# Attention stage: one burst of probabilities times values per head group, key blocks taken from the last to the first

**Profiler page.** The page is one execution under the profiler, slowest core; times in us unless marked ns, Lnnn a source line. Parts: engine busy times, 40 slices in busy tenths (PEclk is TensorE's granted clock), DMA queues, the critical chain, the costliest instruction groups (busy, mean ns, idle before and its releaser), DMA issues.

```text
span 579.7 us, 9680 instructions
## 1 busy us (share of the span) xinstructions
PE 519.0 (90%) x3308; PEld 378.6 (65%) x3308; DVE 412.6 (71%) x1224; ACT 265.5 (46%) x461; POOL 217.1 (37%) x235
## 2 busy tenths in 40 slices
PE   6989988998999999999899989897989998999793
PEld 3767876875555555655548878786747954554693
DVE  4988677358796797798756796968548737973681
ACT  4983242324665664676674334362213308820230
POOL 1244815421232232123244443636552641156064
PEclk9999998998999999999999999999999998979797
DMA  6143583615316216223425313232013130121210
GB/s 211 31 147 110 164 208 112 194 56 169 110 57 192 83 57 184 65 83 86 136 92 237 110 57 113 69 117 64 29 35 85 40 94 1 37 66 36 75 39 25
DMA packets 42208, 56.17 MB, mean 97 GB/s; under 512 B 5842, under 2 KB 22768, under 8 KB 41904
## 3 DMA queue, kind: packets, MB, share of 16 engines
q1 hardware_dynamic: 40112, 51.73, 29.4%
q0 software_dynamic: 2048, 3.83, 2.0%
HBM read 40.77 MB, written 15.07 MB: 96 GB/s over the span
## 4 chain that ended last, share of the span: by engine, by line
PE 56%; DVE 20%; issue 9%; ACT 7%; POOL 4%; DMA 3%; POOLq 0%; SPq 0%; DVEq 0%
PE ps L1190 6%; PE ps L1338 6%; PE ps L1307 6%; PE ps L1192 6%; PE ps L1191 6%; PE ps L1323 5%; PE ps L1424 5%; PE ps L1265 5%; PE ps L1461 4%; DVE xn L821 3%; DVE tile_max L925 2%; PE ps L1310 2%; POOL disp L568 1%; ACT sil L646 1%; POOL xs L540 1%
## 5 line engine op out<-in xcount | busy, mean ns | idle before, releaser
L925 DVE TENSOR_REDUCE tile_max<-ps 128x4 f32<-128x512 f32 x160 | 101.8, 682 | 22.8 <-PE ps L1307 14.2
L646 ACT ACTIVATE sil<-ps 128x512 f32<-128x512 f32 x72 | 43.0, 598 | 90.6 <-PE ps L1192 90.3
L663 ACT ACTIVATE arena_f<-ps 128x512 f32<-128x512 f32 x112 | 61.5, 601 | 26.4 <-PE ps L1323 26.0
L1461 PE MATMUL ps<-maskb,identb 128*128 128x512 bf16 x268 | 68.4, 411 | 5.2 <-ACT mgb L624 5.2
L1190 PE MATMUL ps<-xh,wuh 128*128 128x512 f32 x144 | 64.1, 445 | 9.6 <-DVE xd L912 6.8
L1323 PE MATMUL ps<-arena_r,krow 128*128 128x512 f32 x160 | 69.5, 447 | 1.3 <-issue 1.2
L1307 PE MATMUL ps<-arena_r,qrow 128*128 128x512 f32 x160 | 67.3, 432 | 3.1 <-DVE tile_max L925 2.9
L540 POOL TENSOR_TENSOR xs<-veps,mhalf 128x4 f32<-128x4 f32 x24 | 25.8, 1076 | 98.9 <-DVE veps L814 98.7
L1192 PE MATMUL ps<-xl,wuh 128*128 128x512 f32 x144 | 58.6, 407 | 0.0
L1191 PE MATMUL ps<-xh,wul 128*128 128x512 f32 x144 | 58.3, 405 | 0.0
L560 POOL TENSOR_SCALAR_AFFINE_SELECT arena_f<-arena_f 128x512 f32<-128x512 f32 x32 | 20.4, 638 | 88.4 <-ACT arena_f L663 88.4
(11 more groups left out here) (202 smaller groups left out, 1178.5 us busy)
## 6 DMA issues: line engine op xcount, KB each, us to landing
xf<-cw_rows SPq DMA_DIRECT2D x44, 256.0 KB, 3.7
cwb_own<-cw_rows SPq DMA_DIRECT2D x20, 256.0 KB, 3.8
arena_f<-in_w SPq DMA_DIRECT2D x2, 2048.0 KB, 10.0
qrow<-q_rows SPq DMA_DIRECT2D x16, 192.0 KB
arena_r<-k_rows SPq DMA_DIRECT2D x64, 48.0 KB
krow<-k_rows SPq DMA_DIRECT2D x16, 192.0 KB
arena_r<-q_rows SPq DMA_DIRECT2D x64, 48.0 KB
disp<-empty SPq DMA_DIRECT2D x2, 1056.0 KB, 9.1
```

The source lines that it names most:

```text
L646: sc.activation(sil[:, n % 2, :], GU[n % 2][:, 0, :], ACT.Silu).then_inc(silu_done, 1)
L663: sc.activation(pt[k][:, :, P * (t - k):P * (t - k) + P], src, ACT.Exp, scale=DH ** -0.5).then_inc(exp_done, 1)
L925: v.tensor_reduce(tile_max[g % 2][:, t, k, :], src, X, ALU.max).then_inc(max_done, 1)
L1461: pe.matmul(SL[0], identb[:, :], maskb[:, :].unsqueeze(1).broadcast_to([P, 4, P]), start=True, stop=True)
```

**Old kernel.**

| what | us |
|---|---|
| median of 3 runs | 579.4 (578.9 to 581.76) |
| the profiled execution's own time | 581.73 |
| its span | 579.7 |
| PE busy | 519.0 (90%) |
| DVE busy | 412.6 (71%) |
| ACT busy | 265.5 (46%) |
| POOL busy | 217.1 (37%) |
| row maxima, DVE, 160 of 128x512 | 101.8, 682 ns each |
| exponentials into `arena_f`, ACT, 112 of 128x512 | 61.5, 601 ns each |
| first scores, PE, 160 of 128x512 | 67.3, 432 ns each |
| second scores, PE, 160 of 128x512 | 69.5, 447 ns each |

**Computes.**

```python
def _L0_attn_ref(in_features, q_proj_weight, k_proj_weight, v_proj_weight, o_proj_weight):
    h = 16                                   # 16 heads of 8; in_features is (4, 512, 128)
    q, k, v = (_proj_heads(in_features, w, h) for w in (q_proj_weight, k_proj_weight, v_proj_weight))
    mask = jnp.triu(jnp.full((s, s), MASK_VAL), k=1)[None, None]
    scores = jnp.einsum('bhqd,bhkd->bhqk', q, k) / sqrt(d_k) + mask
    attn = jax.nn.softmax(scores, axis=-1)
    out = jnp.einsum('bhqk,bhkd->bhqd', attn, v)
    out = out.transpose(0, 2, 1, 3).reshape(b, s, -1)
    return jnp.einsum('bsv,mv->bsm', out, o_proj_weight)

x = x + 0.5 * _L0_ffn_ref(_layernorm(x), ...)    # 16 routed experts (4 of them per token) and a shared one
x = x + _L0_attn_ref(_layernorm(x), ...)         # the stage that the change touches
x = x + 0.5 * _L0_ffn_ref(_layernorm(x), ...)
x = x + 0.5 * _L1_ffn_ref(_layernorm(x), ...)    # 8 experts, one per token, capacity 256
x = x + _L1_attn_ref(_layernorm(x), ...)         # a gated linear recurrence over the sequence
x = x + 0.5 * _L1_ffn_ref(_layernorm(x), ...)
```

**Modification.** In each group the second scores are taken through the key blocks from the last (one unit) to the first (four units). The four `PV` calls of a group, until now two and two at steps 6 and 9 of the ten, all stand at step 9; the waits for the exponentials and the zeroed triangles of the whole group stand before the first. `pt[2]` and `pt[3]` get a second buffer for odd groups in `xd`, which the attention stage does not use otherwise; `pt[0]` and `pt[1]` keep one. ScalarE's copy of the finished bank stands three steps later in its list, behind exponentials of the next group.

```diff
--- before.py
+++ after.py
@@ -48,9 +48,8 @@
 
 
 Q_UNITS = [(t, k) for t in range(TB) for k in range(t + 1)]
-K_UNITS = [(k, t) for k in range(TB) for t in range(k, TB)]
+K_UNITS = [(k, t) for k in reversed(range(TB)) for t in range(k, TB)]
 UN = len(K_UNITS)
-K_LAST = [K_UNITS.index((k, TB - 1)) for k in range(TB)]
 K_DIAG = [K_UNITS.index((k, k)) for k in range(TB)]
 QR, MAX_ROW = 4 * 3 * DH, 96
 
@@ -123,9 +122,12 @@
         tile_max = [sb(f"tile_max{i}", [P, TB, TB, 4]) for i in range(2)]
         mpad = [sb(f"mpad{i}", [P, P]) for i in range(2)]
         mrow = [sb(f"mrow{i}", [P, P], F32R) for i in range(2)]
+        xd = sb("xd", [P, NT, ROW])
+        xd_flat = xd[:, :, :].rearrange("p t r -> p (t r)")
         pt_b = sb("pt_b", [P, 1536])
-        pt = [x.rearrange("p (h q) -> p h q", h=4) for x in
-              (arena_f[:, 0:2048], arena_f[:, 2048:3584], pt_b[:, 0:1024], pt_b[:, 1024:1536])]
+        pt = [[x.rearrange("p (h q) -> p h q", h=4) for x in
+               (arena_f[:, 0:2048], arena_f[:, 2048:3584], late[:, 0:1024], late[:, 1024:1536])]
+              for late in (pt_b, xd_flat)]
         pair = sb("pair", [P, 2048])
         ots = [pair[:, S * i:S * i + S] for i in range(2)]
         orec = sb("orec", [P, TB, 4])
@@ -137,12 +139,11 @@
         t4 = sb("t4", [P, 7, TB])
         ohb = sb("ohb", [P, NT, E1], BF16)
         idx_s, idx_t = sb("idx_s", [P, NT], U32), sb("idx_t", [P, NT], U32)
-        xd = sb("xd", [P, NT, ROW])
         xe = [sil[:, i, 0:CAP].rearrange("p (t d) -> p t d", d=P) for i in range(2)]
         dh, dl = ([x[i][:, 0:CAP] for i in range(2)] for x in (xh, xl))
         hT = [pair[:, 1024 * i:1024 * i + 1024].rearrange("p (c t) -> p c t", c=HC) for i in range(2)]
         ring0 = [act[:, i, :] for i in range(3)] + [pair[:, S * i:S * i + S] for i in range(4)] + \
-                [xd[:, :, :].rearrange("p t r -> p (t r)")[:, S * i:S * i + S] for i in range(2)]
+                [xd_flat[:, S * i:S * i + S] for i in range(2)]
         eo = [act[:, i // 4, P * (i % 4):P * (i % 4) + P] for i in range(EO_BUFS)]
         empty = sb("empty", [P, ROW])
 
@@ -359,10 +360,9 @@
                         slots.append(("P2", i - P_LAG))
                         plan_pe.append(("P2", 0, i - P_LAG))
                     g, n = divmod(i - V_LAG, UN)
-                    if i >= V_LAG and n in K_LAST[1::2]:
-                        k = K_LAST.index(n)
-                        plan_pe.append(("PV", 0, TB * g + k - 1))
-                        plan_pe.append(("PV", 0, TB * g + k))
+                    if i >= V_LAG and n == UN - 1:
+                        for k in range(TB):
+                            plan_pe.append(("PV", 0, TB * g + k))
             if key in ("m0", "m1"):
                 for e in range(-1, E1 + 1):
                     if e + 1 < E1:
@@ -556,7 +556,7 @@
                 if n not in K_DIAG:
                     return
                 pool.wait_ge(exp_done, j + 1)
-                d = pt[K_UNITS[n][0]][:, :, 0:P]
+                d = pt[g % 2][K_UNITS[n][0]][:, :, 0:P]
                 pool.affine_select(out=d, in_=d, compare_op=ALU.is_ge, fill=0.0, base=0,
                                    pattern=[[0, 4], [1, P]], channel_multiplier=-1).then_inc(tri_done, 1)
 
@@ -658,9 +658,10 @@
                 k, t = K_UNITS[n]
                 src = SL[slots.index(("P2", j)) % 6].rearrange("p (h q) -> p h q", h=4)
                 sc.wait_ge(p2_done, j + 1)
-                if g and n in K_DIAG:
-                    sc.wait_ge(pv_done, TB * (g - 1) + k + 1)
-                sc.activation(pt[k][:, :, P * (t - k):P * (t - k) + P], src, ACT.Exp,
+                reader = g - 1 if k < 2 else g - 2
+                if reader >= 0 and n in K_DIAG:
+                    sc.wait_ge(pv_done, TB * reader + k + 1)
+                sc.activation(pt[g % 2][k][:, :, P * (t - k):P * (t - k) + P], src, ACT.Exp,
                               scale=DH ** -0.5).then_inc(exp_done, 1)
 
             def besides(key, i):
@@ -771,8 +772,10 @@
                     if key == "at":
                         if 0 <= i - P_LAG < NU:
                             exp_unit(i - P_LAG)
-                        if i >= V_LAG and (i - V_LAG) % UN == UN - 1:
-                            sums((i - V_LAG) // UN)
+                        if i >= V_LAG + UN and (i - V_LAG) % UN == 2:
+                            sums((i - V_LAG) // UN - 1)
+                        if i == NU + V_LAG - 1:
+                            sums(NG - 1)
                 if key in ("m0", "m1"):
                     moe(int(key[1]))
 
@@ -1331,11 +1334,12 @@
                     pe.wait_ge(pv_read, g)
                 if k == 0 and hg == 0:
                     pe.wait_ge(misc_free, at["V", ST_AT, b] + 1)
-                pe.wait_ge(tri_done, TB * g + k + 1)
-                pe.wait_ge(exp_done, UN * g + K_LAST[k] + 1)
+                if k == 0:
+                    pe.wait_ge(tri_done, TB * g + TB)
+                    pe.wait_ge(exp_done, UN * g + UN)
                 for h in range(4):
                     r = 32 * h
-                    ins = pe.matmul(YB[r:r + 32, P * k:S], va[b % 2][:, k, 4 * hg + h, :], pt[k][:, h, :],
+                    ins = pe.matmul(YB[r:r + 32, P * k:S], va[b % 2][:, k, 4 * hg + h, :], pt[g % 2][k][:, h, :],
                                     start=(k == 0), stop=(k == TB - 1), tile_position=(0, r))
                 ins.then_inc(pv_done, 1)
```

**Outcome.** Run time went up by 1.5%.

| | before | changed |
|---|---|---|
| median | 580.58 us (578.9 to 582.6, 4 runs) | 590.03 us (586.6 to 592.89, 4 runs) |
| ratio, 95% interval | 1 | 1.0154 (1.0115 to 1.0193) |
| span of the profiled execution | 579.7 us | 588.1 us |
| start to the first first-score matmul | 123.5 us | 120.2 us |
| from there to the last first-score matmul (the middle) | 162.8 us | 166.4 us |

In the kernel before the last product starts at 299.3 us and ends at 299.6 us; the stretches here run to its end.

What follows compares the result with a forecast made beforehand. The prediction took TensorE's issue to bound the kernel between 150 and 285 us, and ScalarE's exponentials the last groups. Its terms, -4.6 + 1.1 + 1.0 = -2.5 us, gave 576.9 us, range 574.3 to 579.8.

Steps and rivals of the forecast that it cites:

- The saved switch: TensorE in mid-stage: one of two switches into and out of 32-column tiles goes; 0.35 us a group, 13 groups, -4.6 us.
- What VectorE and others lose in mid-stage: VectorE around the merged burst: too few first-score slots ahead, catch-up pause after a layer norm lost; +1 us over four groups.
- The end of the stage: Last groups, paced by ScalarE's exponentials: 2.28 us behind the last exponential, instead of 0.47 behind the last diagonal; +1.1 us.
- The strongest way to the other side: VectorE, up to 8.9 us of work a group plus 2 us starving per long burst, becomes the bound; 583 us.

**Why the prediction was wrong.**

The prediction was 576.9 us (574.3 to 579.8), 2.5 us faster; measured were 590.03 against 580.58 us, 9.5 us slower. Its sum was -4.6 us for saved switches of TensorE between 128-column and 32-column tiles, +1.0 us for VectorE in the heavy groups, +1.1 us at the end of the stage. The main cause of the outcome: TensorE's first burst of products, 1.64 us at step 6 of the ten steps of each group, was a pause in which other chains caught up. With it taken from there TensorE waited 16.4 us instead of 8.3 in the middle of the stage (from the first to the last first score), more than the saved switches gave back; and at the end of the stage, which grew from 13.4 to 19.2 us, the long burst fell onto the critical chain in full.

- **The saved switch: right in the chain, about half of it in the time.** I estimated a merged burst at 2.28 us instead of 1.64 + 0.79; it took 2.29 us, and one 0.43 us first score behind a burst went. That is 0.34 us in the chain, where I had 0.35. With only the seven groups merged that had slack, the middle of the stage shrank from 162.8 to 160.0 us, but only 1.4 us of this lie in the groups with a merged burst and between them, 0.2 us for each. The rest is the kernel before's own profile, which had a granted clock of 0.85 in one other group and a wait of 1.2 us for a late transfer in another, and the medians (577.7 against 579.5 us, ratio 0.9959 to 1.0033) show no clear gain. The Trainium skill ("TensorEngine Tiling (Array Packing)", Key Properties) says that changing the tiling mode drains TensorE; the 0.20 us more of the matmul behind a burst agree with that.
- **What VectorE and others lose in mid-stage: the step that failed.** I allowed 1.0 us, for row maxima in four groups with a layer norm, and took TensorE as the bound of all the rest. TensorE's waits in the middle grew from 8.3 to 16.4 us, and the middle by 3.6 us instead of shrinking by 3.6, though a burst of 1.64 us had moved from it to behind the last first score. The loss is tied to six groups: with only these merged the middle took 171.0 us, 8.2 us more than before (some 1.6 us of it by a fall of the granted clock behind a wait). Five of them are those in which VectorE had at most 1.2 us idle of 10 to 12 (the layer norms of two batches, and the next stage's layer norm and router, which I had not counted); in the sixth TensorE reached the second scores 2.2 us before their row of maxima had come through the DMA, and the first burst had covered that way.
- **It is mostly the place, and less the length.** My first reading of the result blamed the long burst itself. With the burst of 12 groups split again, but at steps 9 and 12, the middle stayed at 166.0 us (changed kernel: 166.4), and TensorE's waits in it at 14.2 us: 5.9 of the 8.1 us by which they had grown come with the place, 2.2 us with the length. I explain the place so, from the schedule: steps are counted in units of TensorE's work, so a chain put between steps 2 and 8 (maxima, their transpose, ScalarE's copy, the DMA to the second scores; transposed outputs, VectorE's normalising, the PSUM bank that the next transposes need) had 1.64 us less for itself when that work left. The row of maxima took 1.8 to 1.9 us through the DMA in 14 of the 16 groups of the kernel before, and 2.5 and 4.9 us in the other two. The Trainium skill ("DMA: Bandwidth & Descriptors", Anatomy of one DMA — SWDGE (gpsimd) path) gives about 2.0 us as the fixed cost of a DMA that GpSimd issues; this one is issued by SyncE, and its 1.8 us are near to that.
- **Neither the reversed order nor the late copy, in the middle.** Merging alone, in the old order, gave a middle of 166.9 us; the changed kernel with the copy back in its old place had one of 166.3 us. VectorE's maxima are a part of it: with the maxima halved in both kernels the changed one still had a middle 3.5 us longer, 2.9 us of it in one group (a wait for operands of 3.0 us instead of 1.4, and a fall of the clock behind it), while its slow loss in the groups behind that fell from 4.0 to 2.3 us. How much each of the other chains has in each group stays open, and moving the burst back to step 6 by longer lags (604.2 us) could not show it, since TensorE waited 8.8 us for the loads of the first scores there.
- **The end of the stage: the second term that was mis-sized.** I allowed 1.1 us; it grew by 5.9, from 13.4 to 19.2 us. Of this 1.6 us are the burst that had stood ahead of the last first score and now comes behind it, which belongs to the middle's account. Once no first scores are left, ScalarE's exponentials set the pace. Before, 3.7 us of bursts stood in the chain; now 8.7 us stand there, for ScalarE finds three scores ahead, 1.6 to 1.8 us of work, and the burst takes 2.3 us. I had seen a burst in the chain for the last group only. 1.8 us of the growth are TensorE's clock: behind a stretch in which it was busy for 3.7 of 5 us the granted clock fell to 1.2 GHz, and the last burst took 4.07 us. The reversed order, which I took to shorten the end, lengthened it: with the bursts merged in the old order the end took 16.1 us at a clock of 1.00, as the last burst could start there 0.9 us before the last exponential had ended. With the burst split at steps 9 and 12 the end took 16.3 us; with two bursts at their old places in the last groups, 13.4 us.
- **The strongest way to the other side** was named: VectorE becomes the bound, 583 us. The direction was right, and VectorE is a part of it, but it did not become the bound (131.9 of the middle's 166.4 us busy), and neither the way through the DMA nor a larger loss at the end of the stage was in it. I had given a slower kernel a chance of 0.09.

**What to carry to other kernels.**

A block of work of the bounding engine is also the cover of every round trip that was placed around it. Before it is moved, list what lies between its old place and the steps before and behind (other engines' arrears, transfers, banks to be freed) and ask each for its slack group by group: a mean over the stage hid here that seven groups could spare the pause (1.4 us won) and six could not (8.2 us lost). At the end of a stage, where another engine takes over the pace, look at each step again: what is hidden in the middle, or by another engine's work, can stand in the chain there.

**What the hardware showed that I had not expected.**

TensorE's clock fell inside a stage that had run at a granted clock of 1.00: behind a stretch in which it was busy for 3.7 of 5 us and then for 2.0 of 3 us, the clock was 0.80 over those 3 us and 0.63 over the next 3, and a burst of 2.29 us took 4.07 us. It came again with the copy back in its old place and with the halved maxima (4.09 us each), and not with the bursts merged in the old order (2.33 us) or split (2.40 us); with the longer lags the last burst took 2.40 us and an earlier one 3.56 us. A kernel that makes TensorE wait a little more pays for it twice at such a place.
